# A state-space mixer with routed experts on one core: the exponential written to SBUF, products two pairs behind, mask rows set by two engines, expert weights streamed through TensorE

### Which function is being tuned?

```python
x = _layernorm(x + mixer(x)); x = _layernorm(x + experts(x))      # x: 4 sequences x 256 tokens x 256
...
# mixer: H = 64 heads of P = 64 channels, G = 8 groups, state N = 128, 4 taps of convolution
proj = jnp.einsum('bld,pd->blp', hidden_states, W_in)
hbc = jax.nn.silu(xc + conv_b[None, :, None]).transpose(0, 2, 1)   # xc: causal convolution over time
dt = jax.nn.softplus(dt + dt_bias)
Lmat = jnp.exp(_segsum(Abar))                                      # decay between two times, 0 above the diagonal
xdt = x_c * dtc[..., None]
scores = jnp.einsum('bclhn,bcshn->bhcls', C_c, B_c)
Y_diag = jnp.einsum('bhcls,bcshp->bclhp', scores * Lmat, xdt)
...
g = y * jax.nn.silu(gate)                                          # then an RMS norm per group
return jnp.einsum('bli,di->bld', out_norm, W_out)
...
# experts: E = 32, H = 64; routing is one row of 32 weights for each sequence
v_all = jnp.einsum('btc,ehc->bteh', hidden_states, w_v)
combined = jnp.einsum('be,bteh->bth', routing, v_all * mask[:, None, :, None])
w_o_dyn = jnp.einsum('be,ehd->bhd', routing, o_weights)
final_output = jnp.einsum('bth,bhd->btd', combined, w_o_dyn)
```

### What was edited?

The exponential goes to SBUF, into one of three `mix` buffers, and VectorE multiplies it there in place. The differences of the next pair wait for the exponential alone. The products of a pair, and all that follows from them (taking y, gating, squares, sums), come one pair later. The mask rows of `cs_l` are cleared and copied by VectorE, and GpSimd sets ones and selects, part of it ahead of the weights; the order of GpSimd's first instructions changes (constants after the two-of mask). In the tail the expert weights become the moving operand (512 columns) with the routing weights stationary, in four strips of 32 output rows; the packed results are transposed (values) or picked with the columns of an identity matrix (outputs), and the combined values then have all 128 rows.

```diff
 TOPK = EXPERTS // 2
+PAD_Q = 32 // BATCH
 NEG = -3.4028234663852886e38
...
     [("x0", 3), ("u", 6)], [("x1", 3), ("u", 7)], [("s", 3)], [("u", 8), ("q", 0)],
-    [("oa", 0), ("ob", 0)], [("u", 9), ("q", 1)], [("oa", 1), ("ob", 1)], [("q", 2)],
+    [("oa", 0), ("ob", 0)], [("u", 9), ("q", 1)], [("oa", 1), ("ob", 1)], [],
 ]
 Y_BUF = [0, 1, 2, 0]
+MIXES = 3
+BEHIND = 2
 SPLIT_T = 5
...
 MISC = ([("x0", 0), ("x1", 0), ("s", 0)]
-        + [use for step in BESIDE for use in step if use[0] not in ("u", "ob")] + [("oa", 2), ("q", 3), ("oa", 3)])
+        + [use for step in BESIDE for use in step if use[0] not in ("u", "ob")] + [("q", 2), ("oa", 2), ("q", 3), ("oa", 3)])
 MISCS = len(MISC)
...
         cs_s = [sb(f"cs_s{k}", [ROWS, PAIRS, 2, P], BF16) for k in range(2)]
-        mix_all = sb("mix_all", [P, 2, 2 * BLK])
-        mix = [mix_all[:, k, :].rearrange("p (c i l) -> p c i l", c=3, i=2) for k in range(2)]
+        mix_all = sb("mix_all", [P, MIXES, 2 * BLK])
+        mix = [mix_all[:, k, :].rearrange("p (c i l) -> p c i l", c=3, i=2) for k in range(MIXES)]
         score = [sb(f"score{k}", [P, BLK]) for k in range(2)]
...
         quarter = sb("quarter", [P, QUART])
-        route = sb("route", [P, 2, QUART, BATCH])
+        route = sb("route", [P, 2, PAD_Q, BATCH])
...
         x1T = conv[0][:, XT * TOK:(XT + KT) * TOK].rearrange("p (k t) -> p k t", k=KT)
-        NB = EHQ * QUART * BATCH
-        wvT = conv[1][:, 2048:2048 + KT * NB].rearrange("p (k h b) -> p k h b", k=KT, b=BATCH)
-        woT = conv[1][:, 2560:2560 + KT * NB].rearrange("p (k h b) -> p k h b", k=KT, b=BATCH)
-        wo_b = conv[1][0:EH, 3072:3072 + BATCH * DM].rearrange("h (b d) -> h b d", b=BATCH)
-        comb = conv[1][0:EH, 4096:4096 + TOK].rearrange("h (b t) -> h b t", b=BATCH)
+        packed = [conv[1][:, w * TOK:(w + 1) * TOK].rearrange("p (a c) -> p a c", a=2) for w in range(2)]
+        wvT = conv[1][:, 2 * TOK:3 * TOK].rearrange("p (k n b) -> p k n b", k=KT, b=BATCH)
+        wo_b = conv[1][:, 3 * TOK:4 * TOK].rearrange("p (b d) -> p b d", b=BATCH)
+        comb = conv[1][:, 4 * TOK:5 * TOK].rearrange("p (b t) -> p b t", b=BATCH)
         x2 = gate[:, 0:NTT * DM].rearrange("p (t d) -> p t d", t=NTT)
...
             sp.wait_ge(cs_stored, 3 * 16)
-            sp.wait_ge(rows_set, ROWS_SET)
+            sp.wait_ge(rows_set, 2 * 3)
+            sp.wait_ge(mask_rows, 2 * 2)
...
                 elif u < CONV_U:
-                    pe.wait_ge(mix_done, QS * n + 1)
+                    pe.wait_ge(exp_done, QS * n)
                 elif u < CONV_U + 2:
...
                         pe.wait_ge(gate_done, GATE_U * GROUPS)
-                    pe.wait_ge(mix_done, QS * g + q)
-                else:
-                    pe.wait_ge(mix_done, QS * g + q + 1)
+                    pe.wait_ge(exp_done, QS * g + q - 1)
+                elif q >= 1 or not isinstance(g, int) or g >= 1:
+                    pe.wait_ge(exp_done, QS * g + q)
                 l_rows, s_rows = cs_l[b % 2], cs_s[b % 2]
...
                     pe.matmul(yp[i * HD:(i + 1) * HD, P:SEQ], lhsT=xdt[b % 2][:, 1, ch],
-                              rhs=mix[q % 2][:, 2, i, :], start=True, stop=False,
+                              rhs=mix[q % MIXES][:, 2, i, :], start=True, stop=False,
                               skip_group_check=True)
...
                     mm = pe.matmul(yp[i * HD:(i + 1) * HD, 0:SEQ], lhsT=xdt[b % 2][:, 0, ch],
-                                   rhs=mix[q % 2][:, 0:2, i, :], start=False, stop=True,
+                                   rhs=mix[q % MIXES][:, 0:2, i, :], start=False, stop=True,
                                    skip_group_check=True)
...
                             differences(g, q + 1, True)
-                        mixed(g, q - 1)
+                        if q >= BEHIND:
+                            mixed(g, q - BEHIND)
                     elif not project:
...
-                mixed(g, QS - 1)
+                mixed(g, QS - 2)
                 if not project:
+                    mixed(g, QS - 1)
+                    sum_squares(g, BATCH - 2)
                     project_out(g, BATCH - 2, 0)
...
                 units(2 * SPLIT_T, 1)
+                mixed(g, QS - 1)
+                units(2 * SPLIT_T + 1, 1)
+                sum_squares(g, BATCH - 2)
                 project_out(g, BATCH - 2, 0)
-                units(2 * SPLIT_T + 1, 1)
                 project_out(g, BATCH - 2, 1)
...
             pe.wait_ge(experts_loaded, 16 * 2 * QUART)
-            for w, src, dst in ((0, wv_sb, misc[0]), (1, wo_sb, misc[1])):
+            for w, src, banks in ((0, wv_sb, misc), (1, wo_sb, [lmat[:, 0, :], lmat[:, 1, :]])):
+                for m in range(EHQ // 2):
+                    j = 32 * (m % 4)
+                    mm = pe.matmul(banks[m // 4][j:j + 32, :], lhsT=route[:, w, :, :].rearrange("p q b -> p (q b)"),
+                                   rhs=src[:, 2 * m:2 * m + 2, :].rearrange("p h c -> p (h c)"), start=True, stop=True)
+                mm.then_inc(tail_pe, 1)
+            pe.wait_ge(tail_a, 1)
+            pe.wait_ge(tail_v, V_ROUTE + 3)
+            for k in range(KT):
+                for a in range(2):
+                    for x in range(2):
+                        mm = pe.transpose(proj[:, k, (2 * a + x) * P:(2 * a + x + 1) * P],
+                                          packed[0][:, a, x * DM + k * P:x * DM + (k + 1) * P], ident[:, :])
+            mm.then_inc(wv_turned, 1)
+            pe.wait_ge(tail_a, 2)
+            pe.wait_ge(tail_v, V_ROUTE + 4)
+            for b in range(BATCH):
+                for a in range(2):
+                    for x in range(2):
+                        n = 32 * (2 * a + x)
+                        mm = pe.matmul(misc[b // 2][n:n + 32, (b % 2) * DM:(b % 2 + 1) * DM],
+                                       lhsT=ident[:, b:P:BATCH], rhs=packed[1][:, a, x * DM:(x + 1) * DM],
+                                       start=True, stop=True)
+                if b % 2 == 1:
+                    mm.then_inc(wo_turned, 1)
+            pe.wait_ge(tail_a, 3)
+            pe.wait_ge(tail_v, V_ROUTE + 5)
+            for b in range(BATCH):
                 for k in range(KT):
-                    for h in range(EHQ):
-                        c0 = (k * EHQ + h) * QUART * BATCH
-                        mm = pe.matmul(dst[:, c0:c0 + QUART * BATCH], lhsT=src[:, h, k * P:(k + 1) * P],
-                                       rhs=route[:, w, :, :], start=True, stop=True)
-                mm.then_inc(tail_pe, 1)
-            for b in range(BATCH):
-                if b == 0:
-                    pe.wait_ge(tail_a, 1)
-                if b >= 2:
-                    pe.wait_ge(tail_a, 1 + b - 1)
-                for k in range(KT):
-                    mm = pe.matmul(proj[0:EH, b % 2, 0:SEQ], lhsT=wvT[:, k, :, b],
+                    mm = pe.matmul((lmat, proj)[b // 2][:, b % 2, 0:SEQ], lhsT=wvT[:, k, :, b],
                                    rhs=x1T[:, k, b * SEQ:(b + 1) * SEQ], start=(k == 0), stop=(k == KT - 1))
                 mm.then_inc(tail_pe, 1)
-                if b == 1:
-                    pe.wait_ge(tail_v, V_ROUTE + 3)
-                    for bb in range(BATCH):
-                        for k in range(KT):
-                            mm = pe.transpose(lmat[0:EH, bb // 2, (bb % 2) * DM + k * P:(bb % 2) * DM + (k + 1) * P],
-                                              woT[:, k, :, bb], ident[:, :])
-                    mm.then_inc(wo_turned, 1)
-            pe.wait_ge(tail_v, V_ROUTE + 4)
             for t in range(NTT):
-                pe.wait_ge(tail_a, 2 + t // 2)
+                if t % 4 == 0:
+                    pe.wait_ge(tail_v, V_ROUTE + 6 + t // 4)
+                pe.wait_ge(tail_a, 4 + t // 2)
                 if t >= 2:
-                    pe.wait_ge(tail_v, V_ROUTE + 4 + t - 1)
+                    pe.wait_ge(tail_v, V_ROUTE + 7 + t - 1)
                 b = t // 2
...
                     act.wait_ge(l_ready, QS * g + q + 1)
+                    act.wait_ge(y_ready, QS * g + (q + 1 if q else MIXES))
                     pair = pair_banks(q, not project)
-                    act.activation(pair, pair, ACT.Exp, scale=-1.0).then_inc(exp_done, 1)
+                    act.activation(mix_all[:, q % MIXES, :], pair, ACT.Exp, scale=-1.0).then_inc(exp_done, 1)
                     if q >= 1:
                         oldest_taps(q - 1)
-                    if p == 2 and b >= 1:
+                    if p == 3 and b >= 1:
                         square(g, b - 1)
...
             act.wait_ge(tail_pe, 3)
-            act.activation(wvT[:, :, :, :].rearrange("p k h b -> p (k h b)"), misc[0][:, :], ACT.Copy) \
-                .then_inc(tail_a, 1)
+            act.activation(packed[0][:, 0, :], misc[0][:, :], ACT.Copy).then_inc(tail_a, 1)
+            act.wait_ge(tail_pe, 4)
+            act.activation(packed[1][:, 1, :], lmat[:, 1, :], ACT.Copy).then_inc(tail_a, 1)
```

(141 more changed lines are left out.)

3 lines of the change are left out of this document (1 added, 2 removed).

### What does the profiler show before the change?

One profiled execution on the slowest core, in us unless ns is written; L12 is line 12 of the kernel. 1 busy time (PEld: TensorE's weight loads), 2 busy tenths in 40 slices (PEclk: granted clock), 3 DMA queues, 4 the chain that ended last, 5 costly groups with the idle time before them and its releaser, 6 DMA issues.

```text
span 730.8 us, 10597 instructions
## 1 busy us (share of the span) xinstructions
PE 634.7 (87%) x3480; PEld 449.8 (62%) x3480; DVE 444.8 (61%) x764; ACT 395.0 (54%) x522; POOL 377.8 (52%) x287
## 2 busy tenths in 40 slices
PE   5357899999998899988998899899999998984795
PEld 3235456765676567855784568656765676563793
DVE  4387587358742985288626873687358743975105
ACT  6366464766565655766466746665766556521001
POOL 6974576617581666446653666275717661452001
PEclk9868799999999999999999999999999999997556
DMA  6102020003000200021000200020001046000001
GB/s 247 47 1 55 7 102 3 3 2 105 3 3 2 104 4 3 1 71 37 3 1 5 102 4 1 3 103 3 3 0 34 3 96 137 4 1 1 0 1 58
DMA packets 11973, 24.89 MB, mean 34 GB/s; under 512 B 5912, under 2 KB 9368, under 8 KB 10392
## 3 DMA queue, kind: packets, MB, share of 16 engines
q1 hardware_dynamic: 11928, 24.25, 10.9%
HBM read 22.21 MB, written 2.03 MB: 33 GB/s over the span
## 4 chain that ended last, share of the span: by engine, by line
PE 53%; DVE 24%; issue 9%; ACT 6%; POOL 5%; DMA 2%; DVEq 1%; SPq 1%; ACTq 0%; POOLq 0%
PE proj L393 17%; PE misc L478 15%; DVE mix_all L838 8%; DVE conv L809 6%; PE misc L610 4%; ACT lmat L720 3%; PE yps L457 3%; DVE xdt L824 3%; PE lmat L393 3%; PE yps L452 3%; PE misc L407 3%; DVE y_all L847 3%; PE lmat L436 2%; POOL y_all L1166 1%; PE misc L467 1%
## 5 line engine op out<-in xcount | busy, mean ns | idle before, releaser
L1158 POOL TENSOR_TENSOR conv<-conv,shifted 128x506 f32<-128x506 f32 x96 | 125.9, 1314 | 132.2 <-DVE conv L809 131.6
L838 DVE TENSOR_TENSOR mix_all<-lmat,score 128x768 f32<-128x768 f32 x120 | 114.5, 954 | 91.2 <-ACT lmat L720 90.8
L393 PE MATMUL proj<-x_hi,w_hi 128*128 128x512 f32 x280 | 125.2, 447 | 20.0 <-DVE conv L809 18.6
L720 ACT ACTIVATE lmat<-lmat 128x768 f32<-128x768 f32 x120 | 95.6, 797 | 69.7 <-PE lmat L438 67.3
L809 DVE SCALAR_TENSOR_TENSOR conv<-proj,taps,conv 128x510 f32<-128x510 f32 (+1 forms) x152 | 113.0, 744 | 15.5 <-ACT shifted L672 12.8
L478 PE MATMUL misc<-wo_nw,y_all 128*128 128x256 f32 x512 | 120.3, 384 | 0.0
L393 PE MATMUL proj<-x_hi,w_lo 128*128 128x512 f32 x280 | 112.7, 402 | 0.0
L393 PE MATMUL proj<-x_lo,w_hi 128*128 128x512 f32 x280 | 111.8, 399 | 0.0
L1166 POOL TENSOR_TENSOR y_all<-y_all,gate 128x1024 f32<-128x1024 f32 x32 | 75.7, 2367 | 68.3 <-DVE y_all L847 68.3
L661 ACT ACTIVATE conv<-proj,taps 128x512 f32<-128x512 f32 x76 | 59.1, 777 | 91.9 <-PE proj L393 91.6
L478 PEld LDWEIGHTS misc<-wo_nw,y_all 128*128 128x128 f32 x512 | 96.2, 191 | 20.0 <-issue 3.5
(11 more groups left out here) (165 smaller groups left out, 926.5 us busy)
## 6 DMA issues: line engine op xcount, KB each, us to landing
w_raw<-w_in SPq DMA_DIRECT2D x8, 1280.0 KB, 5.6
wo_raw<-w_out SPq DMA_DIRECT2D x8, 512.0 KB, 5.8
conv<-w_v SPq DMA_DIRECT2D x4, 512.0 KB, 8.3
w_raw<-w_o SPq DMA_DIRECT2D x4, 512.0 KB, 16.2
conv<-xT SPq DMA_DIRECT2D x1, 1024.0 KB, 4.9
acc<-x_rows SPq DMA_DIRECT2D x1, 1024.0 KB, 7.3
cs_l<-cs_l_dram SPq DMA_DIRECT2D x64, 9.0 KB
cs_s<-cs_s_dram SPq DMA_DIRECT2D x64, 6.0 KB
```

What stands on the lines that cost most here:

```text
L393: mm = pe.matmul(unit_bank(n, u), lhsT=w[:, j, k, :], rhs=x[:, k, half * HALF:(half + 1) * HALF], start=(i == 0), stop=(i == len(parts) - 1))
L720: act.activation(pair, pair, ACT.Exp, scale=-1.0).then_inc(exp_done, 1)
L838: dve.tensor_tensor(mix[q % 2][:, :, :, :], pair_banks(q, last).rearrange("p (c i l) -> p c i l", c=3, i=2), score[b % 2][:, :].rearrange( ...
L1158: pool.tensor_tensor(dst, dst, src, ALU.add).then_inc(conv_done, 1)
```

### How long did it take before?

| | |
|---|---|
| time, median of 3 | 733.5 us (730.05 to 734.57) |
| the profiled execution | 732.6 us, its span 730.8 us, mean granted clock 0.937 |
| TensorE matmul busy | 634.7 us (87%), 3480 instructions |
| VectorE, ScalarE, GpSimd busy | 444.8 us (61%), 395.0 us (54%), 377.8 us (52%) |
| chain that ended last | TensorE 53%, VectorE 24%, ScalarE 6%, GpSimd 5% |
| differences into `lmat` (L436), whole kernel | 33.4 us idle ahead of them, 26.8 us of it for the multiply L838 |
| exponential (L720), 128x768 | 120 times, 797 ns |
| opening: projections (L393) | 18.6 us idle, for the taps L809 |
| opening, GpSimd: ones (L1258), copies (L1262), select (L1267) | 5.5, 4.1 and 2.2 us |
| tail: routing times expert weights (L610) | 128 instructions of 16 columns, 27.5 us |

### Faster or slower?

Change in run time: -4.3%.

The kernel after takes 700.09 us (median of 4, 699.19 to 700.89) against 731.77 us (median of 4, 729.58 to 734.57) for the kernel before; the table of before has the first three of these four executions. The ratio is 0.9565, 95% interval 0.9523 to 0.9607, so the change saves 4.4%. The profiled execution has a span of 699.2 us (before 730.8).

A forecast was written before the change was run, and what follows sets the result against it. The prediction took TensorE as the bound in the group loop; 733.5 us less 20 (loop), 10 (opening) and 11 (tail) gave 692.5 us. It predicted 692 us, 8 in 10 between 677 and 713.

The forecast's parts named there:

- the tail: After the last group: 32 instructions of 512 columns replace 128 of 16 columns taking 27.5 us; net gain 11 us.
- the loop: Group loop: freeing the PSUM tile after the exponential removes nearly all of 26.8 us of TensorE stalls; net gain 20 us.
- The opening: Before the loop: TensorE stalls 18.6 us on taps, traced to GpSimd's mask rows; gain 10 us, then VectorE's cumulative sums limit.
- I give back 7 us: Loop: 7 us lost to later last-pair products, gating and output projection at each group's end, and multiplies reading two SBUF tiles.
- The way to slower: Multiplies with two SBUF operands contend with GpSimd, 1.73 us each, 93 us more, a third surfacing: about 743 us.
- The price per element: VectorE's 64x1024 additions, 2306 ns or 2.25 ns an element, seemed to contend with GpSimd; basis for 1.73 us per multiply.

### Why was the prediction right in its total and wrong in its parts?

The measured 700.09 us lies inside the forecast 677 to 713 us, 8 us above its point of 692. The direction and the size class were right, but two terms of the sum were far off and cancelled in good part, so that the total came so near is in part luck. The forecast took 41 us off 733.5 us; the measured saving was 31.7 us off 731.77 us.

1. **The main cause of the measured gain is the tail, not the loop.** The tail went from 49.1 to 28.1 us. With the old tail put back into the changed kernel it took 720.74 us against 700.09 us, so the expert weights as the moving operand are worth 20.6 of the 31.7 us. The prediction gave this term 11 us. The step that was mis-sized is the time of the new form: it charged 9 us for the 32 instructions of 512 columns and 7 us for the transposes, the selecting instructions and the copies, 16 us in all; they took 9.1 us (the 32 products 6.2 us, 671.08 to 677.23; the rest 2.9 us). Four products whose outputs lie in different strips of 32 partitions run side by side. The first sixteen took 3.64 us at a granted clock of 0.50, 0.23 us each. In the output projection, which uses the whole array, 256 columns took 0.23 us (30.0 us for 128 instructions between 250 and 409 us of the kernel before, at a clock of 0.98 to 1.00), so one product of 512 columns alone would take about 0.94 us at half the clock (an estimate from that row), four times what was measured. The prediction had read from the rows that half-array products overlap, but counted only part of this fourfold overlap. Another 2.6 us came behind it, where the last stretch shrank from 21.6 us (709.25 to the end) to 19.0 us (680.15 to the end).

   The Trainium skill, page "TensorEngine Tiling (Array Packing)", section "Key Properties", says that separate tiles of the array can load weights and multiply in parallel, and its section "Theoretical Speedup" gives up to 4x for a dimension of 32. The trace agrees, with 0.23 us against the estimated 0.94 us.

2. **The opening was right.** The prediction said that GpSimd's mask rows hold the first tap addition and so TensorE, and took 10 us. The first exponential came 11.3 us earlier, and with the old opening put back the kernel took 711.18 us, 11.1 us more. In the opening TensorE's waits for the taps fell from 18.6 to 6.5 us. That VectorE's cumulative sums become the limit was right too: in the kernel after, the chain that ended last runs on VectorE from 28.1 to 54.3 us, through them and the taps, and then through the transfers of the sums until 63.0 us.

3. **The loop is where it failed.** The wait on the multiply (26.8 us) did go, as forecast. The failed step is the "I give back 7 us": 24 us came back as new waits of TensorE, 14.4 us on the taps and 9.8 us on the score, and the loop gained 4.5 us instead of 20 (4.5 to 6.9 us if the same loop in the two runs with the old tail and the old opening, 533.6 and 532.9 us, is counted in). Their cause is that the multiply's operands moved. With both in SBUF it does not run beside a GpSimd instruction that reads SBUF: a multiply that starts during GpSimd's gating takes 1.92 us instead of 0.95 us and ends 0.81 us after the gating does; the tap addition that starts behind a multiply takes 1.92 us instead of 1.27 us. VectorE is then late with the taps and the scores, and TensorE waits for those. Three runs show it. With the exponential back in PSUM and the products still two pairs behind, no multiply exceeded 959 ns, the new waits vanished, the old ones returned (28.4 us) and the kernel took 697.44 us. With GpSimd's elementwise work cut to a few columns the changed kernel's loop fell by 21.7 us, and the loop of the kernel before with the same cut by only 1.4 us. And the exponential in SBUF put alone into the kernel before made it slower, 747.7 us against 732.07 us. That the later products caused the new waits was the rival reason, and the first two of these runs rule it out.

   The Trainium skill, page "SBUF — State Buffer", section "Who interferes with whom", says that a VectorE instruction with two SBUF inputs contends with a GpSimd instruction that reads SBUF, that the port pair they share is an exclusive lock and the order of issue decides who blocks, and that with at most one SBUF input, outside the two-port modes, there is no contention. The trace agrees on all three: the multiply waits for the gate's end (1.92 us), the addition waits behind the multiply (1.92 us), and with one operand in PSUM both keep their times (0.96 and 1.27 us).

4. **The last group was left out of the sum.** It grew from 65.3 to 70.5 us. In its part with pairs (600.6 to 634.1 us) the chain that ended last runs on VectorE for 22.4 of 33.5 us (before 11.0 of 29.0 us), so slowed multiplies (up to 2.73 us) lie on the path. With the exponential in PSUM it took 64.5 us. ScalarE also waits there for a free `mix` buffer, eleven times and 16.9 us in all; no run takes these waits away alone. With GpSimd's work cut it fell by 10.8 us against 4.2 us in the kernel before with the same cut, so about 6.6 us of it hang on the collisions.

5. **The way to slower was the right mechanism with too large a size.** The prediction named the contention and gave 3% to an end above 741 us, at 1.73 us for every multiply, 93 us in all, of which a third would surface. Only 33 of 128 multiplies were above 1.2 us (28 of them in the seven groups of the loop), and the mean was 1.212 us against 954 ns, 33 us in all. But far more than a third reached the span: the cut of GpSimd's work took 20.3 us more from the loop and 6.6 us more from the last group of the changed kernel than from the kernel before, 26.9 us together (GpSimd's own longer tap additions are part of that). The price per element, 2.25 ns from VectorE's 64x1024 additions, was misread as a slower rate. The trace of before shows it starting 0.17 us behind GpSimd, waiting, and then running at 1.05 ns an element (GpSimd above, VectorE below):

```profile
49.97 1.39 POOL L1158 TENSOR_TENSOR conv<-conv,shifted 128x506 f32<-128x506 f32 x1 [1.80 <-DVE conv L809]
50.14 2.30 DVE L1018 TENSOR_TENSOR conv<-conv,y_all 64x1024 f32<-64x1024 f32 x1
```

   GpSimd's addition ends at 51.36 us and VectorE's at 52.44 us, 1.08 us later, so 1.22 us of its 2.30 us were a wait. The contention should have stood in the likeliest case, with a size taken from how many multiplies overlap a GpSimd instruction, and not only in the tail of the range.

The measured sum: 11.3 + 4.5 - 5.2 + 21.0 = 31.6 us, the difference of the two spans.

### What carries over to other kernels?

Before an operand is moved from PSUM to SBUF to free a bank earlier, look at what GpSimd does meanwhile: a VectorE operation with two SBUF inputs and a GpSimd operation that reads SBUF run one after the other, and here new waits of 24 us stood in the place of the 26.8 us removed. A small operand that must meet a large matrix belongs on the stationary side, with outputs in separate strips of 32 partitions so that four products run at once; this turned 27.5 us into 9.1 us, transposes and selection included. And when a chain of waits is removed on the bounding engine, ask what the engine next behind it (here VectorE, 61% busy before and 69% after) will be late with.

### What did the runs show of the hardware that was not expected?

- 128 products of 16 columns kept TensorE busy without a gap for 27.5 us and the granted clock stayed at 0.50, the 1.2 GHz level, all that time. In the new form the 512-column products that follow the same kind of idle stretch ran at 0.50 from 671 to 675 us, and the clock was 0.87 on average from 675 to 680 us and 1.00 from 680 us on:

```profile
671.00:675.00 4.00, 3.92 (x20) 0.99 (x24) 0.24 (x2) 0.21 (x1) 0.00 (x0) 0.50 0.00 0
675.00:680.00 5.00, 5.00 (x56) 2.42 (x48) 2.44 (x4) 1.58 (x3) 0.00 (x0) 0.87 0.00 0
680.00:685.00 5.00, 5.00 (x25) 4.49 (x20) 1.08 (x3) 1.53 (x4) 0.00 (x0) 1.00 0.00 0
```

  The columns of these stretches are the length, the busy time of TensorE, weight loads, VectorE, ScalarE and GpSimd, then the clock, DMA share and GB/s. So part of the tail's gain is clock: the second sixteen products took 2.81 us where the first took 3.64 us, and the sixteen products of 256 columns with x that come next took 5.7 us behind the old form and 4.2 us behind the new one. The old form stayed at the low level to its end.

- The exclusion lasts for the whole instruction, not for a share of it: in the last group a multiply that started 0.43 us into a 2.35 us gating took 2.73 us, which is the 1.92 us that were left of the gating and 0.81 us of its own. The gating lost nothing.
